# Rows kept packed in the order of the chosen experts, gathered during them, stored by indirect transfers at the end, and the first shared weights split in that stage

## The diff under test

- The rows stay in the order of the chosen expert, without the padding between experts ("packed"). VectorE works out two more sets of places in attention: where packed row r lies in the padded buffer, and where each input row goes in the packed order. GpSimd scatters the numbers of the input rows to those places (16 indirect transfers of 128 numbers, two behind each of eight groups of heads), and the sync engine reads them back at the end of attention.
- Of the 16 gathers, 13 are issued by GpSimd during the chosen block, one in each step from step 5 on, and 3 stay at the start of the routed block.
- The first two chunks of the shared weights and the router's weights are loaded during the chosen block (from step 3) and split there (steps 8 to 12). Their buffers live through both blocks, and the two row buffers of the routed block take the place of the chosen weights.
- The final rows are stored by GpSimd with indirect transfers to their input places, and no longer by the sync engine with direct ones.

```diff
+        start, pad, step = (few[5][:, 16 * n:16 * n + 16] for n in (1, 2, 3))
+        start, pad, step = start[:, 0:E + 1], pad[:, 0:E], step[:, 0:E - 1]
+        iota_r = few[7][:, 0:NT]
+        beyond = few[3][:, 0:NT * (E - 1)].rearrange("p (t e) -> p t e", e=E - 1)
...
                             clear()
                 if s[0] == "CW" and s[1] + 4 < E * KC:
                     load_cw(s[1] + 4)
+            sp.wait_ge(ids_out, 16 * NT)
+            sp.dma_start(token, token_rows.rearrange("(t p) a -> p (t a)", p=P), allow_slow_non_contiguous=True).then_inc(token_in, 16)
+            sp.wait_ge(token_in, 16)
             sp.wait_ge(x1_out, 16 * QT * B)
 
         @block.gpsimd
...
                       allow_small_or_imprecise_dtypes=True).then_inc(consts_ready, 1)
+            pool.iota(iota_r, pattern=[[P, NT]], base=0, channel_multiplier=1,
+                      allow_small_or_imprecise_dtypes=True).then_inc(consts_ready, 1)
+            pool.iota(number[:], pattern=[[P, NT]], base=0, channel_multiplier=1).then_inc(consts_ready, 1)
...
                     g = s[1]
                     pool.wait_ge(yh_done, g + 1)
                     pool.tensor_tensor(yT_lo[:, g % 4, :], y_f, yT_hi[:, g % 4, :].bitcast(F32), ALU.subtract).then_inc(yl_done, 1)
+                    for t in range(2 * (g - 1), 2 * g):
+                        if 0 <= t < NT:
+                            pool.wait_ge(place_done, 1)
+                            pool.indirect_dma_start(out=token_rows, out_offset=bass.IndirectOffsetOnAxis(ap=place[:, t:t + 1], axis=0),
+                                                    in_=number[:, t:t + 1], in_offset=None).then_inc(ids_out, 16)
                 elif kind == "ZB":
                     b = s[1]
...
                     for e in range(E):
                         then(dve.tensor_tensor(ends[:, e + 1:e + 2], ends[:, e:e + 1], ntile[:, e:e + 1], ALU.add))
                     then(dve.tensor_scalar(base, ends[:, 0:E], float(P), None, ALU.mult))
+                    then(dve.memset(start[:, 0:1], 0.0))
+                    for e in range(E):
+                        then(dve.tensor_tensor(start[:, e + 1:e + 2], start[:, e:e + 1], pre[:, NT, e:e + 1], ALU.add))
+                    then(dve.tensor_tensor(pad, base, start[:, 0:E], ALU.subtract))
+                    then(dve.tensor_tensor(step, pad[:, 1:E], pad[:, 0:E - 1], ALU.subtract))
+                    shape = [P, NT, E - 1]
+                    then(dve.tensor_tensor(beyond, full(iota_r, shape, 2), full(start[:, 1:E], shape, 1), ALU.is_ge))
+                    then(dve.tensor_tensor(beyond, beyond, full(step, shape, 1), ALU.mult))
+                    then(dve.tensor_reduce(picked1, beyond, AX, ALU.add))
+                    then(dve.tensor_tensor(picked1, picked1, iota_r, ALU.add))
+                    then(dve.tensor_copy(packed[:], picked1))
                 elif s == ("RT2", 2):
                     within = counted[:, 0:NT * E].rearrange("p (t e) -> p t e", t=NT)
                     shape = [P, NT, E]
...
                     then(dve.tensor_tensor(picked, posf, sel, ALU.mult))
                     then(dve.tensor_reduce(picked1, picked, AX, ALU.add))
                     dve.tensor_copy(pos[:], picked1).then_inc(pos_done, 1)
+                    dve.wait_ge(pos_done, 1)
+                    then(dve.tensor_tensor(posf, posf, full(pad, shape, 1), ALU.subtract))
+                    then(dve.tensor_tensor(picked, posf, sel, ALU.mult))
+                    then(dve.tensor_reduce(picked1, picked, AX, ALU.add))
+                    dve.tensor_copy(place[:], picked1).then_inc(place_done, 1)
                     shape = [1, NS, E - 1]
...
+    def load(self, sp, c, slot):
+        KC = self.width // (2 * P)
+        for m in range(2):
+            sp.dma_start(self.raw[:, slot, m * KC * P:(m + 1) * KC * P].rearrange("p (k n) -> p k n", k=KC),
+                         self.both[m][:, c * P:(c + 1) * P].rearrange("(k p) n -> p k n", p=P)).then_inc(self.raw_in[slot], 16)
+        sp.dma_start(self.raw[:, slot, self.width:], self.down_rows[c * P:(c + 1) * P, :]).then_inc(self.raw_in[slot], 16)
...
+def shared_weights(nc, stack, sems, C, F, RW, shared):
+    def sb(name, shape, dt):
+        return stack.enter_context(nc.sbuf_tensor(f"shared_{name}", shape, dt))
+
+    def sem(name):
+        return sems.enter_context(nc.semaphore(f"shared_{name}"))
+
+    KC = C // P
+    WU, GW = 2 * KC * P, 2 * KC * F
+    SW = 2 * (WU + C)
+    raw = sb("raw", [P, 2, WU + C], F32)
+    held = sb("held", [P, 2 * SW + 2 * GW], F32R)
+    hi, lo = (held[:, n * SW:(n + 1) * SW].rearrange("p (b w) -> p b w", b=2) for n in range(2))
+    return SharedWeights(raw, held, hi, lo, sb("wr_raw", [P, KC, RW], F32), sb("wr_hi", [P, KC, RW], F32R), sb("wr_lo", [P, KC, RW], F32R),
+                         [sem("raw_in0"), sem("raw_in1")], sem("small_in"), sem("up_high"), sem("up_low"), sem("down_high"), sem("down_low"),
+                         sem("wr_done"), WU, shared[0:2], shared[2])
...
             for s in range(4):
                 load_x(s)
             for s in range(NS):
+                if s == 3:
+                    weights.load(sp, 0, 0)
+                    for n, cols in ((0, slice(0, -1)), (1, slice(weights.wr_raw.shape[2] - 1, None))):
+                        sp.dma_start(weights.wr_raw[:, :, cols], router[n].rearrange("(k p) e -> p k e", p=P),
+                                     allow_slow_non_contiguous=True).then_inc(weights.small_in, 16)
+                    weights.load(sp, 1, 1)
                 sp.wait_ge(x2_done, s + 1)
                 sp.dma_start(sorted_y[s * P:(s + 1) * P, :], z[:, s % 4, :]).then_inc(stored[s % 4], 16)
                 if s + 4 < NS:
...
         def _(pool):
-            for s in range(NS):
+            for s in range(NS - 1):
                 pool.wait_ge(veps_done, s + 1)
                 pool.tensor_tensor(rstd[:, s % 2:s % 2 + 1], veps[:, s % 2:s % 2 + 1], powm[:, 0:1], ALU.pow).then_inc(rstd_done, 1)
+                if s >= 5:
+                    t = s - 5
+                    for r in range(4):
+                        pool.wait_ge(stored[r], 16 * ((t + EXTRA - r + 4) // 4))
+                    pool.indirect_dma_start(out=acc[:, t, :], out_offset=None, in_=sorted_y[0:(t + EXTRA + 1) * P, :],
+                                            in_offset=bass.IndirectOffsetOnAxis(ap=packed[:, t:t + 1], axis=0)).then_inc(x2_of[t], 16)
+            s = NS - 1
+            pool.wait_ge(veps_done, s + 1)
...
                 if s >= 2:
                     act.wait_ge(y_full, s - 1)
                 act.copy(hT_hi[s % 2][:], psH[:, s % 2, :].rearrange("p (k n) -> p k n", k=KC)).then_inc(h_high, 1)
+                if s in (SPLIT_AT, SPLIT_AT + 2):
+                    slot = (s - SPLIT_AT) // 2
+                    act.wait_ge(weights.raw_in[slot], 48)
+                    act.copy(weights.hi[:, slot, 0:weights.width], weights.raw[:, slot, 0:weights.width]).then_inc(weights.up_high, 1)
+                elif s in (SPLIT_AT + 1, SPLIT_AT + 3):
+                    slot = (s - SPLIT_AT) // 2
+                    act.copy(weights.hi[:, slot, weights.width:], weights.raw[:, slot, weights.width:]).then_inc(weights.down_high, 1)
+                elif s == SPLIT_AT + 4:
+                    act.wait_ge(weights.small_in, 32)
+                    act.copy(weights.wr_hi[:], weights.wr_raw[:]).then_inc(weights.wr_done, 1)
...
                                   hT_hi[s % 2][:].bitcast(F32), ALU.subtract).then_inc(h_low, 1)
                 if s:
                     normalise(s - 1)
+                slot = (s - SPLIT_AT) // 2
+                if s in (SPLIT_AT, SPLIT_AT + 2):
+                    up = (slice(None), slot, slice(0, weights.width))
+                    dve.wait_ge(weights.up_high, slot + 1)
+                    dve.tensor_tensor(weights.lo[up], weights.raw[up], weights.hi[up].bitcast(F32), ALU.subtract).then_inc(weights.up_low, 1)
+                elif s in (SPLIT_AT + 1, SPLIT_AT + 3):
+                    down = (slice(None), slot, slice(weights.width, None))
+                    dve.wait_ge(weights.down_high, slot + 1)
+                    dve.tensor_tensor(weights.lo[down], weights.raw[down], weights.hi[down].bitcast(F32), ALU.subtract).then_inc(weights.down_low, 1)
+                elif s == SPLIT_AT + 4:
+                    dve.wait_ge(weights.wr_done, 1)
+                    dve.tensor_tensor(weights.wr_lo[:], weights.wr_raw[:], weights.wr_hi[:].bitcast(F32), ALU.subtract).then_inc(weights.wr_done, 1)
             residual(NS - 1)
             normalise(NS - 1)
 
     return [(stored[r], 16 * ((NS - r + 3) // 4)) for r in range(4)]
 
...
                 if n + 2 < len(steps):
                     sp.wait_ge(su_low, n + 1)
                     sp.wait_ge(sd_low, n + 1)
-                    load_shared(n + 2)
+                    weights.load(sp, steps[n + 2][1], n % 2)
 
             def load_x(s):
```

(120 more changed lines are left out.)

10 lines of the change are left out of this document (1 added, 9 removed).

## What the kernel has to compute

```python
# x: (4, 512, 512); tokens: (4, 512); ctx: (4, 512, 512), one matrix for each of 4 experts
x = layernorm(x + causal_attention(x))                       # 16 heads of 32
# the second block: the token number picks one expert of 4
expert = minimum(token // 6250, 3)
for e in range(4):
    y = (silu(x @ ctx[e].T) * (x @ ctx[e].T)) @ ctx[e].T     # taken where expert == e
x = layernorm(x + y)
# the third block: 8 routed experts, top 2, and one shared expert of width 1408
p = softmax(x @ Wr); w, picked = top_k(p, 2)
moe = sum(w[k] * swiglu(x, Wg[picked[k]], Wu[picked[k]], Wd[picked[k]]) for k in range(2))
out = layernorm(x + moe + sigmoid(x @ Wsg) * swiglu(x, Sg, Su, Sd))
```

## The kernel as it stood

| | before |
|---|---|
| median of 3 runs | 1329.55 us (1327.08 to 1329.63) |
| the profiled execution: its own time, its span | 1322.46 us, 1320.7 us |
| granted TensorE clock, mean over the span | 0.945 of full speed |
| TensorE matmuls busy | 1201.6 us, 91% |
| VectorE, ScalarE, GpSimd busy | 677.9 us, 455.9 us, 240.0 us |
| the chosen block | about 472 to 608 us of the span |
| TensorE from 604 to 612 us, from 612 to 620 us | busy 0.54 and 2.23 us, granted clock 0.72 and 0.50 |
| TensorE from 620 to 630 us, from 630 to 640 us | busy 8.38 and 7.32 us, granted clock 0.60 and 1.00 |

### One profiled run, no edit

The page is one execution under the profiler, slowest core; times in us unless marked ns, Lnnn a source line. Parts: engine busy times, 40 slices in busy tenths (PEclk is TensorE's granted clock), DMA queues, the critical chain, the costliest instruction groups (busy, mean ns, idle before and its releaser), DMA issues.

```text
span 1320.7 us, 20044 instructions
## 1 busy us (share of the span) xinstructions
PE 1201.6 (91%) x6404; PEld 958.6 (73%) x6404; DVE 677.9 (51%) x1469; ACT 455.9 (35%) x698; POOL 240.0 (18%) x358
## 2 busy tenths in 40 slices
PE   7879998998997869994899979999999999899995
PEld 5556676676675558883588758898888988678884
DVE  5654555556456446664457524443433432676744
ACT  3343434334334222221343223333434442333331
POOL 2021314313314310004100720000000000333200
PEclk8988898899899979997999979999999999999998
DMA  7366642432423222225133745244444431666530
GB/s 219 86 231 197 214 140 80 113 96 65 113 70 108 78 87 88 81 73 185 63 97 96 253 146 162 88 140 146 141 143 140 165 121 49 192 183 191 153 119 32
DMA packets 129275, 169.72 MB, mean 129 GB/s; under 512 B 17552, under 2 KB 70800, under 8 KB 129168
## 3 DMA queue, kind: packets, MB, share of 16 engines
q1 hardware_dynamic: 115552, 136.90, 33.4%
q0 software_dynamic: 8496, 28.32, 6.3%
q10 hardware_dynamic: 5120, 3.16, 1.0%
HBM read 95.98 MB, written 47.19 MB: 108 GB/s over the span
## 4 chain that ended last, share of the span: by engine, by line
PE 48%; DVE 4%; issue 4%; ACT 2%; POOL 2%; DMA 2%; ACTq 1%; SPq 1%; DVEq 0%; POOLq 0%
PE routed_ps L1344 15%; PE routed_ps L798 14%; PE chosen_psG L798 4%; PE chosen_psY L798 4%; PE routed_ps L1363 3%; PE routed_ps L1365 2%; PE routed_ps L1364 2%; POOL routed_rows_io L1286 2%; DMA routed_wdraw<-in_L_ffn_Wd_dram 1%; PE routed_ps L1309 1%; DVE routed_held L1685 1%; ACT routed_held L1512 1%; PE routed_ps L1385 1%; PE chosen_psX L879 1%; PE chosen_psH L898 1%
## 5 line engine op out<-in xcount | busy, mean ns | idle before, releaser
L449 PE MATMUL psT<-store 128*128 128x512 f32 x576 | 159.1, 424 | 5.6 <-DVE store L663 3.4
L732 DVE CUSTOM_DVE_ANT_0 psS<-psS,attn_mask 128x512 f32<-128x512 f32 (+3 forms) x256 | 119.2, 512 | 44.6 <-PE psS L515 44.2
L619 ACT ACTIVATE acc<-psE 128x512 f32<-128x512 f32 x160 | 93.4, 599 | 135.0 <-PE psE L536 133.3
L449 PEld LDWEIGHTS psT<-store 128*128 128x128 f32 x576 | 115.5, 208 | 31.9 <-DVE acc L722 2.3
L1344 PE MATMUL routed_ps<-routed_first,routed_held 128*128 128x512 f32 x528 | 129.8, 399 | 3.8 <-issue 3.8
L1344 PE MATMUL routed_ps<-routed_later,routed_held 128*128 128x512 f32 x528 | 126.3, 395 | 4.2 <-issue 2.9
L1344 PEld LDWEIGHTS routed_ps<-routed_later,routed_held 128*128 128x128 f32 x528 | 99.5, 190 | 28.9 <-DVE routed_held L1685 4.9
L1344 PEld LDWEIGHTS routed_ps<-routed_first,routed_held 128*128 128x128 f32 x528 | 100.8, 193 | 25.1 <-issue 4.2
L798 PE MATMUL routed_ps<-routed_held,routed_h_hi 128*128 x624 | 116.2, 328 | 0.9 <-DVE routed_h_lo L1723 0.4
L1286 POOL DMA_INDIRECT routed_rows_io<-sorted_y,routed_pos x32 | 37.4, 1169 | 429.4 <-DMA sorted_y<-routed_rows_io 355.6
L392 POOL TENSOR_SCALAR_AFFINE_SELECT acc<-acc 128x256 f32<-128x256 f32 (+1 forms) x160 | 58.0, 368 | 298.0 <-ACT acc L619 296.9
(11 more groups left out here) (248 smaller groups left out, 2010.9 us busy)
## 6 DMA issues: line engine op xcount, KB each, us to landing
sorted_x<-attn_zero SPq DMA_DIRECT2D x19, 768.0 KB, 4.9
routed_sraw<-in_L_ffn_Sg_dram SPq DMA_DIRECT2D x44, 256.0 KB
routed_sraw<-in_L_ffn_Su_dram SPq DMA_DIRECT2D x44, 256.0 KB
routed_sraw<-in_L_ffn_Sd_dram SPq DMA_DIRECT2D x44, 256.0 KB
routed_rows_io<-sorted_x SPq DMA_DIRECT2D x39, 256.0 KB, 2.8
sorted_y<-routed_rows_io SPq DMA_DIRECT2D x39, 256.0 KB, 2.7
attn_qS<-attn_ch_hi SPq DMA_DIRECT2D x128, 64.0 KB
attn_kS<-attn_ch_hi SPq DMA_DIRECT2D x112, 64.0 KB
```

The source lines that it names most:

```text
L449: last = pe.matmul(out, lhs[a](k), rhs[c](k), start=(s[-1] == 0 and k == 0), stop=(s[-1] == 2 and k == KC - 1))
L619: act.activation(p_f[:, u, :], psE[:, n % 2, :], ACT.Exp, scale=SCALE).then_inc(exp_done, 1)
L732: last = dve.tensor_tensor_reduce(scores, scores, mask[:, (3 - t) * P:T], 1.0, BELOW_ALL, ALU.add, ALU.max, rowmax[:, g % 2, t, i:i + 1])
```

## Measured

Change in run time: +0.77%.

| | before | after |
|---|---|---|
| median of ten runs each | 1327.63 us (1321.72 to 1329.63) | 1337.51 us (1332.33 to 1340.88) |
| ratio, 95% interval | | 1.0077 (1.0057 to 1.0097) |
| profiled execution: its own time, its span | 1322.46 us, 1320.7 us | 1337.62 us, 1335.9 us |

The two profiled executions lie 15.2 us apart and the medians 9.9 us.

A forecast was written before the change was run, and what follows sets the result against it. TensorE was taken to starve between the chosen and routed blocks. Gain of 11 us, less 1.5 (VectorE instructions), 0.5 (reading back) and 4.5 (end), gave -4.5 us: 1325 us, range 1317 to 1332 us.

The forecast's parts named there:

- Gap between the two blocks: Between chosen and routed block: TensorE's turns start about 608 us, 8 us won; fewer splits and waits bring it to 11 us.
- Nothing lost in the chosen block: Chosen block: TensorE is always busy; added splits and gathers fit idle time of VectorE, ScalarE and GpSimd, costing nothing.
- Row numbers: In attention: the scatters of row numbers only delay masks that have slack; no cost was counted.
- The added VectorE instructions: Routing, before a row maximum TensorE awaits: twelve small instructions add 2.6 us, partly hidden by a later wait: 1.5 us lost.
- Reading the numbers back: End of attention: reading the row numbers back may outlast attention by 0.5 us.
- The end: Final stores by GpSimd: 3.2 us more for issuing four stores, about 1.3 us for slower landing, 4.5 us lost.
- The strongest way to the other side: Slow clock leaves 5 us of gain, row numbers return in 4 us, end costs 6 us: 1335 us; slower given 0.18.

## Looking back

### Why the prediction was wrong

**The outcome.** The forecast was 1325 us, 0.3% faster than 1329.55; the kernel took 1337.5 us against 1327.6, a ratio of 1.0077. The main cause is the scatter of the row numbers: 16 indirect transfers of 128 numbers of 4 bytes to neighbouring places of an 8 KB buffer in DRAM. Without them and their reading back the kernel was faster than before (0.9948), so they cost 1.29%, 17 us. With the same numbers scattered to (and read back from) places 512 bytes apart the ratio was 0.9978, so 13 of the 17 us, 9 to 17 by the intervals, come from the writes being neighbours. The second cause is the indirect final stores: alone in the kernel before they gave 1.0060, 8 us. With both left out the rest of the change took 0.9909 of the time before, 12 us less (7 to 17), so the gain that was forecast is there, and the two costs outweigh it. These three figures add up to 13 us of loss and 10 were measured, which their intervals cover.

**Gap between the two blocks: 11 us forecast, about right.** The step said that the turns could start when the chosen block's end is passed, 8 us earlier, with 3 us more from fewer splits and waits. Measured: TensorE's first turn came 1.4 us and no longer 8.9 us behind the chosen block's last normalise, and the stretch from there to the first scatter by routed expert went from 111.5 to 107.1 us: 12.0 us in all. A second trace with the old gap, that of the kernel before with indirect final stores, has 8.6 and 109.2 us there, against which it is 9.4 us.

**Nothing lost in the chosen block: off by 3 us.** The block took 137.6 us and not 134.6, and 137.1 to 137.6 in the other kernels that have this part of the change. Each tile took about 6.47 us and not 6.40 (TensorE's products 406 ns and not 402 to 403 each). This is so from the first tiles on: two tiles took 12.93 us and not 12.79 before the first added load was issued at 523.7 us, so the added transfers and splits are not what slows them, and the cause is open. Another 1.5 us were lost in the last tile. Before its last group of products TensorE pauses for 2.1 us in both kernels; in the changed one the granted clock then fell to 0.50, the lower level of 1.2 GHz, where it had stayed at 1.00 before, and the group, from the wait to VectorE's sum, took 4.6 us and not 3.1. Why it fell is open too.

**Row numbers: the step that failed.** The prediction looked at the scatters only as time of GpSimd, called the masks behind them (GpSimd's causal masks of the attention weights) slack, and gave their data no price at all. The first half is right where they stood: with GpSimd held at the same places by memsets of about the same length and no transfers, the ratio was 0.9942, the same as with nothing there (0.9948). But the transfers delayed others. Behind the first pair of scatters the DMA engines were as busy as otherwise and moved 110 GB/s where they moved 297 with the writes 512 bytes apart, and the copies that build the k stack (the keys of the heads as stacked high and low parts) came late. From the first scatter on TensorE waited for them 10.4 us in three waits of up to 4.6 us, where it waited 0 to 1.2 us in the kernels without scatters and 0.8 us with the spaced ones. In those 6 us behind the first pair it was busy for 1.41 us, and for all 6 with the spaced writes. Moved to later groups, far from the zero stores (those that clear the sorted buffers early in attention), the scatters gave back 7 us but still cost: the ratio was 1.0026, against 0.9948 without. There 5.2 us of what attention lost lie at a late k stack and 5.9 us in the last groups, where TensorE waited 6.0 us for GpSimd's masks and not 3.8. So their moment is a part, and GpSimd's time is slack early in attention but perhaps not at its end.

The Trainium skill, "DMA: Bandwidth & Descriptors", Specifications, says that below 512 bytes a DMA engine does a read-modify-write. No run here shows such a step as such. The runs show that size alone did not set the price: 4-byte writes 512 bytes apart are as far below that size, and they cost 4 us in all and not 17.

**The added VectorE instructions: 1.5 us forecast, not told apart.** They did lengthen TensorE's wait for the row maximum from 1.48 to 4.10 us, the 2.6 us that were forecast before some of it is hidden. No run leaves them out alone, and the traces are no finer: the same instruction of head group 0 comes anywhere from 87.6 to 94.1 us in the eight of them.

**Reading the numbers back: 0.5 us forecast, 0.2 us in the traces.** The chosen block's first load followed VectorE's last instruction by 0.53 us, and by 0.30 us before, so the numbers were back almost when the rest was done.

**The end: 4.5 us forecast, 7.3 us in the trace, 8 us alone.** Of the two terms, the issue was nearly right: from VectorE's last sum to the end of the last issue it went from 9.1 to 12.8 us, 3.8 us more against 3.2. The landing was taken as 1.3 us, which no row showed. From the last issue to the end of the span it took 9.0 us with GpSimd's indirect stores and 5.5 us with the direct ones, 3.5 us more, and all of that lies behind the last moved byte (7.7 us and 3.6 us). The Trainium skill, "DMA: Bandwidth & Descriptors", Issuing engine by pattern, has the path of the sync engine as generally the faster one. The trace agrees, with 1.82 us for four issues against 5.0.

**The strongest way to the other side** named a slow return of the row numbers and an end of 6 us. It had the kernel slower, at 1335 us (with the 1.5 us of VectorE its terms add up to 1336), but by a path that did not happen: the numbers came back in time. It was the scattering that cost.

**What stays open.** Why neighbouring small writes slow other transfers is not shown. Early in attention the lost time lies in the packets of the sync engine's queue, which take longer for fewer bytes. With the scatters in a later group the records show no data moving for 4 us while TensorE waits for the k stack, so there the time passes where this profile has no row. The 4 us that the row numbers still cost at 512 bytes apart are not taken apart either; their interval reaches from nothing to twice that.

### What to carry to other kernels

A scatter of small pieces is priced by what it does to the other transfers in flight and not by the issuing engine's time alone: look for the engine that waits on a DMA right behind it. If small numbers must go through DRAM, spread their places: at 512 bytes apart 13 of 17 us came back here, and no other distance was tried. Moving them away from other large stores gave back 7 us here. Indirect stores at the very end of a kernel cost 8 us here, and the trace has all of it behind the last sum, so the last tiles should leave by direct transfers where they can.

### What the runs showed of the hardware that was not expected

- 2048 writes of 4 bytes into one 8 KB buffer, in 16 transfers, cost 13 us more than the same writes 512 bytes apart, through copies of another queue that came late. In 6 us behind two of these transfers the DMA engines, as busy as otherwise, moved 110 GB/s and not 297.
- The span ends 7.5 to 8.8 us after the last moved byte when the last transfers are GpSimd's indirect ones (six traces), and 2.5 and 3.6 us after it when they are the sync engine's (two traces).
- GpSimd held eight times for about 2.5 us in groups 1 to 8 of attention changed nothing that can be measured (0.9942 against 0.9948).
